# Sinkhorn balancing of both batches in one set of instructions, and attention split into six strands in a written order

## The diff under test

`Streams` keeps small tiles of its own for each batch, and a new stage, `Balance`, balances the matrices of both batches: 300 instructions over 128 elements a partition in the place of 600 over 64. It begins when both batches' exponents are there. `Streams` of either batch is then in two parts, before and after it. `Attend` no longer has ticks; its steps are the ticks of six small stages, for loads of the stacks (`q`), maxima (`m`), their transposes (`t`), scores and exponents with the causal mask (`e`), values (`v`) and outputs (`o`), and `TURNS` names each. The mask now stands in the same tick as its exponent rather than one later. The values wait for the projection's V by themselves, and the scores' loads only for its stores.

```diff
@@ Streams
-        elif self.bal_at <= t < self.gate_at:
-            self.balance(dve, t - self.bal_at)
...
-            dve.wait_ge(self.balanced.sem, self.balanced.at + 6 * self.ITERS)
-            dve.tensor_scalar(g.h_mix[:, :, :], g.h_mix[:, :, :], g.h_gt[:, 1:2], None, ALU.mult).then_inc(done.sem, 1)
+            dve.wait_ge(self.balance.balanced.sem, self.balance.balanced.at + 6 * self.ITERS)
+            dve.tensor_scalar(g.h_mix[:, b, :, :], g.h_mix[:, b, :, :], g.h_gt[self.b][:, 1:2], None, ALU.mult).then_inc(done.sem, 1)
...
-    def balance(self, dve, k):
-        g, n = self.g, self.N
-        byrow = g.h_mix[:, :, :].rearrange("p t (i j) -> p (t i) j", j=n)
-        bycol = g.h_mix[:, :, :].rearrange("p t (i j) -> p t j i", j=n)
+class Balance(Stage):
+    def __init__(self, g, streams):
+        self.g, self.streams, self.steps = g, streams, 6 * Streams.ITERS
+        self.balanced = g.signals.take("h_balanced", self.steps)
+        self.ticks = range(self.steps)
...
+    def dve(self, dve, t):
+        g, n = self.g, Streams.N
+        both = g.h_mix[:, :, :, :].rearrange("p b t m -> p (b t) m")
+        byrow = both.rearrange("p t (i j) -> p (t i) j", j=n)
+        bycol = both.rearrange("p t (i j) -> p t j i", j=n)
         sums, inverse = g.h_m4[:, :], g.h_i4[:, :]
-        if k > 0:
-            dve.wait_ge(self.balanced.sem, self.balanced.at + k)
-        step = k % 6
+        if t == 0:
+            for stage in self.streams:
+                dve.wait_ge(stage.exped.sem, stage.exped.at + 2)
+        else:
+            dve.wait_ge(self.balanced.sem, self.balanced.at + t)
+        step = t % 6
         if step == 0:
             op = dve.tensor_reduce(sums, byrow, AX.X, ALU.add)
         elif step == 2:
-            op = dve.tensor_tensor(byrow, byrow, inverse.unsqueeze(2).to_broadcast([P, NI * n, n]), ALU.mult)
+            op = dve.tensor_tensor(byrow, byrow, inverse.unsqueeze(2).to_broadcast([P, NT * n, n]), ALU.mult)
...
@@ Attend
-    def pe(self, pe, t):
-        for m in self.maxima[t]:
-            self.fill_maxima(pe, m)
-        if 0 <= t < self.all_s:
-            self.fill_scores(pe, t)
-        for og, j in self.values.get(t, ()):
-            self.add_values(pe, og, j)
...
+        if og == 0 and self.project is not None:
+            pe.wait_ge(self.project.v_out.sem, self.project.v_out.at + j // self.project.per_unit + 1)
...
+class Maxima(Stage):
+    def pe(self, pe, t):
+        self.attend.fill_maxima(pe, t)
+    def dve(self, dve, t):
+        self.attend.reduce_maxima(dve, t)
...
+class Scores(Stage):
+    def pe(self, pe, t):
+        self.attend.fill_scores(pe, t)
+    def act(self, act, t):
+        self.attend.exponents(act, t)
+    def pool(self, pool, t):
+        self.attend.mask(pool, t)
...
@@ TURNS, the order of the ticks (first line of each)
-    a2 w2 a2 w6 l w2 a2 w a14 w a w a3 w a2 w a2 w2 a w a10 w a2 w2 a w a2 c2 a c3 w a c a3 w c2 a3 c a c a c a c w2
...
+    w10 m5 q m2 q2 l m t m q m3 e m e t m e m e m2 v e m v e q e v t w2 q e o m2 v m e m v m e2 o m w v e2 w v m w e
...
@@ weave
-                   "a": [all_of(a00)] + [body_of(x) for x in (a01, a10, a11, a20, a21, a30, a31)],
-                   "c": [lead_of(a01)],
...
-                   "s": [all_of(s0), all_of(s1)], "r": [all_of(x) for x in (r20, r21, r30, r31)]}
+                   **{letter: [all_of(part(x)) for x in (a00, a01, a10, a11, a20, a21, a30, a31)] for letter, part in (
+                       ("q", lambda x: x.stacks), ("m", lambda x: x.maxima), ("t", lambda x: x.turns),
+                       ("e", lambda x: x.scores), ("v", lambda x: x.values), ("o", lambda x: x.outs))},
...
+                   "s": [some_of(s0, 0, s0.gate_at), some_of(s1, 0, s1.pre_at), all_of(balance),
+                         some_of(s0, s0.gate_at, s0.ticks[-1] + 1), some_of(s1, s1.pre_at, s1.ticks[-1] + 1)], "r": [all_of(x) for x in (r20, r21, r30, r31)]}
```

More of the change, by code:

```diff
@@ L1059, in __init__ @@
             after = {j: ((j + 1) * self.pairs - 1, 2) for j in range(NI)}
+        self.order = sorted(after, key=lambda j: (after[j][0] + after[j][1], j))
         self.n_m, self.n_u = len(self.max_units), len(self.score_units)
         self.all_m, self.all_s = self.n_m * self.groups, self.n_u * self.groups
[L1062 to L1083, removed]
+        self.pieces = [(og, j) for og in range(self.groups) for j in self.order]
         s = g.signals
@@ L1116, in __init__ @@
         self.fill_probabilities()
+        self.stacks, self.maxima, self.turns = Stacks(self), Maxima(self), Turns(self)
+        self.scores, self.values, self.outs = Scores(self), Values(self), Outs(self)
     def scored_by(self, n):
@@ L1126, in scored_by @@
         return self.before, self.before.groups - SLOTS + n
[L1128 to L1150, removed]
-        for m in self.maxima[t]:
-            self.m_fill[m] = g.banks.fill_pair(self.maxed, m + 1, (self, t))
-        if 0 <= t < self.all_s:
[L1154 to L1158, removed]
     def q_at(self, n, p, half):
@@ L1186, in value_part @@
         return unit, {0: 0, 1: P, 2: p * 2 * P, 3: 0}[j], j * P
-    def sp(self, sp, t):
-        g, a = self.g, self.a
[L1190 to L1233, removed]
@@ L1235, in pe, with load_ones @@
-    def pe(self, pe, t):
-        for m in self.maxima[t]:
-            self.fill_maxima(pe, m)
-        if 0 <= t < self.all_s:
-            self.fill_scores(pe, t)
-        for og, j in self.values.get(t, ()):
-            self.add_values(pe, og, j)
[L1242 to L1245, removed]
+    def load_ones(self, sp):
+        g = self.g
+        if self.before is not None:
+            sp.wait_ge(self.before.scored.sem, self.before.scored.at + self.before.all_s)
+        for half in range(2 if self.split else 1):
+            low = 64 * half + self.rows
+            sp.dma_start(g.ks[low:low + 1, :, :, :].rearrange("r s h t -> r (s h) t"),
+                         g.ones_row.unsqueeze(1).to_broadcast([1, SLOTS * 2, T])).then_inc(self.ones_here.sem, 16)
@@ new lines, in load @@
+    def load(self, sp, n):
+        g, a = self.g, self.a
+        if n == 0 and self.project is not None:
+            for stored in self.project.stored:
+                sp.wait_ge(stored.sem, stored.at + 48)
+        free = self.scored_by(n)
+        if free is not None:
+            stage, group = free
+            sp.wait_ge(stage.scored.sem, stage.scored.at + (group + 1) * stage.n_u)
+        slot, first = (self.base + n) % SLOTS, n * self.hb
+        done = self.stacked[n].sem
+        for half in range(2 if self.split else 1):
+            low = 64 * half
+            step = 2 if self.split else 1
+            sp.dma_start(g.qs[low:low + self.rows, slot, :, :],
+                         self.stack_dram[self.b, first + half:first + self.hb:step, :, :].rearrange("h r t -> r h t"))\
+                .then_inc(done, 16)
+            if a.kv == a.h:
+                sp.dma_start(g.ks[low:low + self.rows, slot, :, :],
+                             self.stack_dram[self.b, a.h + first + half:a.h + first + self.hb:step, :, :]
+                             .rearrange("h r t -> r h t")).then_inc(done, 16)
+            elif a.kv > 1:
+                sp.dma_start(g.ks[low:low + self.rows, slot, 0, :],
+                             self.stack_dram[self.b, a.h + first * a.kv // a.h, :, :]).then_inc(done, 16)
+            elif n == 0:
+                sp.dma_start(g.ks[low:low + self.rows, self.b, 0, :],
+                             self.stack_dram[self.b, a.h, :, :]).then_inc(done, 16)
@@ new lines, in place @@
+    def place(self, sp, n):
+        g = self.g
+        slot, here = (self.base + n) % SLOTS, self.pairs * NI
+        sp.wait_ge(self.m_neg.sem, self.m_neg.at + n + 1)
+        for half in range(2):
+            if self.split:
+                dst = g.qs[64 * half + self.rows:64 * half + self.rows + 1, slot, :, :]
+            else:
+                dst = g.qs[self.rows:self.rows + 1, slot, half:half + 1, :]
+            sp.dma_start(dst.rearrange("o p (i q) -> o (p i) q", q=P),
+                         g.mn[half * here:half * here + here, (self.base + n) % 2, :]).then_inc(self.placed[n].sem, 16)
@@ L1329, in turn_out @@
         mm.then_inc(self.turned.sem, 1)
-    def act(self, act, t):
-        if t in self.takes:
-            self.take(act, self.takes[t])
-        if 0 <= t < self.all_s:
-            self.exponents(act, t)
-        if t in self.turns:
-            self.negate(act, self.turns[t])
     def exponents(self, act, s):
@@ L1351, in fill_probabilities @@
             for u in range(self.n_u):
-                last = max(self.piece[og, j] for j in self.order
+                last = max(self.pieces.index((og, j)) for j in self.order
                            for p in range(self.pairs) if self.value_part(j, p)[0] == u)
@@ L1367, in take, with mask @@
         act.activation(g.ou[:, (self.base + og) % 2, :], g.po[:, :], ACT.Copy).then_inc(self.taken.sem, 1)
[L1369 to L1371 removed]
```

(172 more changed lines are left out.)

107 lines of the change are left out of this document (43 added, 64 removed).

## What the kernel has to compute

```python
def _L0_attn_ref(...):                       # 32 heads of 16, one k/v head; layers 1 to 3: 8, 32, 32 heads
    scores = jnp.einsum('bqhd,bkd->bhqk', q, k1) / jnp.sqrt(jnp.float32(HD))
    scores = jnp.where(causal, scores, -jnp.inf)
    attn = jnp.einsum('bhqk,bkd->bqhd', jax.nn.softmax(scores, axis=-1), v1)
    return attn.reshape(b, t, H * HD) @ wo_w.T + wo_b

def _L1_ffn_ref(x, W_res, W_pre, W_post, ...):
    x_norm = x * jax.lax.rsqrt(jnp.mean(x * x, axis=-1, keepdims=True) + RMS_EPS)
    H_res = sinkhorn_log((x_norm @ W_res.T).reshape(B, T, n, n) + H_res_base)   # 50 iterations
    H_pre  = jax.nn.softmax(x_norm @ W_pre.T + H_pre_base, axis=-1)
    H_post = jax.nn.softmax(x_norm @ W_post.T + H_post_base, axis=-1)
    H_res = (1.0 - g) * I + g * H_res
    y = jnp.einsum('btnc,btn->btc', x_streams, H_pre) @ W_branch
    x_mixed = jnp.einsum('btij,btjc->btic', H_res, x_streams)
    return (x_mixed + jnp.einsum('btc,btn->btnc', y, H_post)).reshape(B, T, nC)

for layer in (0, 1, 2, 3):
    xn = _layernorm(x, axis=-1)
    x = x + attn[layer](xn) * _silu(ffn[layer](xn))
```

## Where the time went without the edit

| | before |
|---|---|
| median of 3 runs | 1330.84 us |
| profiled execution | 1323.33 us, span 1321.3 us |
| TensorE (PE) busy | 1063.8 us, 81% |
| VectorE (DVE) busy | 862.6 us, 65% |
| ScalarE (ACT) busy | 581.8 us, 44% |
| GpSimd (POOL) busy | 328.6 us, 25% |
| mean granted TensorE clock | 0.909 |
| in the chain that ended last | DVE 33%, PE 30%, ACT 5%, DMA 3% |

### Its profile

How to read it: one execution, slowest core, us unless ns; L and a number is a source line. 1 busy time by engine, 2 the same in 40 slices (tenths; PEclk the granted TensorE clock), 3 DMA queues, 4 the chain that set the end, 5 groups by cost and what they waited for, 6 DMA issues and landing times.

```text
span 1321.3 us, 20167 instructions
## 1 busy us (share of the span) xinstructions
PE 1063.8 (81%) x7480; PEld 446.7 (34%) x7480; DVE 862.6 (65%) x1775; ACT 581.8 (44%) x801; POOL 328.6 (25%) x516
## 2 busy tenths in 40 slices
PE   3899999996779677756758666588889987999878
PEld 2444444442234322424323111232223343434424
DVE  5322221003567789989798999957978687757764
ACT  3433333001564643315533366555665666444562
POOL 2145444004653111101121000158310042111230
PEclk9889999997799768878979599788999998999999
DMA  8322220004110001100202000033102111220200
GB/s 314 117 72 72 72 72 0 0 0 104 51 43 17 13 13 31 60 13 15 71 28 79 19 19 19 17 113 111 47 23 82 48 45 34 61 73 29 66 14 32
DMA packets 54901, 69.74 MB, mean 53 GB/s; under 512 B 9526, under 2 KB 43444, under 8 KB 54800
## 3 DMA queue, kind: packets, MB, share of 16 engines
q1 hardware_dynamic: 50828, 58.57, 14.2%
q0 software_dynamic: 3984, 9.98, 2.7%
HBM read 49.45 MB, written 18.82 MB: 52 GB/s over the span
## 4 chain that ended last, share of the span: by engine, by line
DVE 33%; PE 30%; ACT 5%; issue 4%; DMA 3%; SPq 2%; POOL 0%; DVEq 0%; ACTq 0%
DVE w_mx L1402 15%; PE w_banks L667 9%; PE w_po L1317 7%; PE w_banks L1299 4%; PE w_banks L1271 3%; ACT w_pr L1345 2%; PE w_banks L1259 2%; DVE w_region L1867 2%; DVE w_region L1889 2%; PE w_banks L1327 2%; PE w_banks L1553 2%; DMA stack_scratch<-sl_region 1%; DVE w_region L1886 1%; DVE att L1021 1%; DVE w_region L1884 1%
## 5 line engine op out<-in xcount | busy, mean ns | idle before, releaser
L1345 ACT ACTIVATE w_pr<-w_banks 128x1024 f32<-128x1024 f32 (+1 forms) x312 | 313.8, 1014 | 301.9 <-PE w_banks L1299 301.2
L1402 DVE TENSOR_REDUCE w_mx<-w_banks 128x2 f32<-128x1024 f32 (+3 forms) x352 | 373.4, 1082 | 110.0 <-PE w_banks L1271 108.7
L1384 POOL TENSOR_SCALAR_AFFINE_SELECT w_pr<-w_pr 128x512 f32<-128x512 f32 (+1 forms) x184 | 109.2, 595 | 447.0 <-ACT w_pr L1345 446.7
L1299 PE MATMUL w_banks<-w_qs,w_ks 49*128 49x512 f16 (+7 forms) x832 | 134.3, 350 | 64.8 <-ACT w_pr L1345 30.2
L1271 PE MATMUL w_banks<-w_ks,w_qs 48*128 48x512 f16 (+7 forms) x832 | 143.0, 359 | 25.3 <-DVE w_mx L1402 21.8
L78 PE MATMUL f_pp<-xt,sl_region 128*128 128x512 f16 x672 | 149.5, 383 | 2.4 <-POOL sl_region L504 2.4
L1317 PE MATMUL w_po<-w_pr,w_vz 128*17 128x512 f32 (+7 forms) x1152 | 144.2, 538 | 2.1 <-ACT w_ou L1367 2.1
L1259 PE MATMUL w_banks<-mask_half,ident_half 64*128 64x128 bf16 (+1 forms) x768 | 68.6, 259 | 42.9 <-DVE w_mx L1402 25.5
L480 DVE TENSOR_TENSOR sl_region<-sl_region,f_pp 128x512 f32<-128x512 f32 x28 | 19.3, 688 | 120.6 <-ACT sl_region L495 120.6
L78 PEld LDWEIGHTS f_pp<-xt,sl_region 128*128 128x128 f16 x672 | 65.2, 99 | 84.0 <-issue 6.1
L1299 PEld LDWEIGHTS w_banks<-w_qs,w_ks 49*128 49x128 f16 (+1 forms) x832 | 40.8, 99 | 122.1 <-ACT w_pr L1345 55.7
(11 more groups left out here) (223 smaller groups left out, 1487.8 us busy)
## 6 DMA issues: line engine op xcount, KB each, us to landing
stack_scratch<-sl_region SPq DMA_DIRECT2D x102, 128.0 KB
w_qs<-stack_scratch SPq DMA_DIRECT2D x96, 96.0 KB, 2.3
sl_region<-in_L_gu SPq DMA_DIRECT2D x14, 512.0 KB
w_stage<-in_L_w POOLq DMA_DIRECT2D x36, 128.0 KB, 2.4
sl_region<-in_L_down SPq DMA_DIRECT2D x14, 256.0 KB
stack_scratch<-p_qk SPq DMA_DIRECT2D x24, 128.0 KB
w_ks<-stack_scratch SPq DMA_DIRECT2D x32, 96.0 KB, 2.6
bw_stage<-in_L_w SPq DMA_DIRECT2D x4, 640.0 KB, 9.9
```

The costliest lines, as they stand in the source:

```text
L1299: mm = pe.matmul(g.banks.pair_at(f)[:, half, at:at + T - q0], g.ks[base:base + self.rows + 1, k_slot, k_place, j * P:(j + 1) * P], g.qs[ba ...
L1345: act.activation(g.probs.at(self.pr_fill[s])[:, :, 0:width], g.banks.pair_at(self.s_fill[s])[:, :, 0:width], ACT.Exp, scale=self.a.scale). ...
L1384: pool.affine_select(out=diagonal, in_=diagonal, compare_op=ALU.is_ge, fill=0.0, base=0, pattern=pattern, channel_multiplier=-1).then_inc( ...
L1402: dve.tensor_reduce(out, g.banks.pair_at(self.m_fill[m])[:, :, 0:heads * keys].rearrange("q h (p k) -> q h p k", k=keys), AX.X, ALU.max).t ...
```

## A guess before measuring

The prediction took VectorE to be the limit where layer 1's two batches are balanced. It summed 1331 - 60 (balance) + 20 (work moved behind) - 25 (strands) to about 1266 us, 8 times in 10 between 1228 and 1304.

## Measured

The edit saved 4.2% of the run time.

The changed kernel takes 1272.45 us (median of 4 runs, 1270.83 to 1275.08), against 1331.11 us for the kernel before in the same comparison: a ratio of 0.958 with a 95% interval of 0.9548 to 0.9612. It is 58.7 us faster, where 65 us were predicted.

What follows compares the result with a forecast made beforehand.

Steps and rivals of the forecast that it cites:

- VectorE is the limit where the batches are balanced: Layer 1's balancing, 440 to 840 us: VectorE busy 357.16 of 400 us, TensorE only 270.53 at a granted clock of 0.82.
- VectorE is left with about 70 us less: Balance lines: 300 operations with gaps removed, 82 us; wider remaining ones add 10 us for tensor operations, some 2 for reciprocals.
- 0.8 ns for each further element: Balance sums and products: growth from 270 to 424 ns between 64 and 256 elements, so about 50 ns for 64 more.
- 20 ns for the 16 further elements of a reciprocal: Balance reciprocals: 16 more elements were claimed to cost the 100 reciprocals some 2 us in all.
- no less than about 90 us: Joint balance of layer 1: as a chain of dependent operations it cannot take less than about 90 us.
- nine tenths of this saving, some 60 us, come off the time: Balancing stretch: VectorE is busy nine tenths of it, so of about 70 us saved some 60 us show.
- 20 us are lost since work falls behind the balance: Batch 0 waits for batch 1's norm: less work beside the balance, more behind 840 us; a loss of 20 us.
- the place named: The stretch behind 840 us, where TensorE is busy 420.28 of 481 us already and more work was to fall.
- the strands give 25 us: Attention: six strands let maxima, scores and values move singly, cutting waits of 60.8 and 141.9 us behind 840 us; 25 us gained.
- The way to the other side: Joint balance idles TensorE, pushes a batch of layer 2 behind: 80 us back, about 1342 us; slower by over 1%: 0.04.

## Review

### Why the prediction was right, and which of its terms missed

The main cause is the one that the prediction named: the time came off because each of the 300 balance steps is one VectorE operation for both batches and not one for each. With the changed order and strands kept and two operations over 64 elements put back in each step, the kernel took 1325.98 us beside 1326.2 us of the kernel before (ratio 1.0007, 0.9978 to 1.0037), while the changed kernel took 1272.45 us, 58.7 us less than the kernel before beside it. All the difference to the changed kernel lay up to the end of the balance, which is 183.4 us long with narrow operations and 128.2 us with wide ones; behind it the two ran alike. The step for both batches needs both batches' exponents, so it comes with the new order. That order was no faster than the old one with narrow operations in it, but it decides what the wide ones are worth, as the third point says. Whether an order laid for narrow steps of both batches would have gained something is open. Point by point, in the spans of profiled executions (1321.3 us before, 1268.8 after, 52.5 us between them):

- **That VectorE is the limit where the batches are balanced: right for the joint balance, half right for the old order.** In the joint balance it is busy 117.02 of 128.20 us, and TensorE 64.00 us at a granted clock of 0.64. That is a mean between its two levels of 1.2 and 2.4 GHz, after a stretch at 0.91 in which it was busy 96 of 111 us. In the kernel before, VectorE was busy 90% of the balancing stretch too, but work taken out of it there came back only by half.
- **That VectorE is left with about 70 us less: the term was too large; 51.5 us was measured.** The prediction took 0.8 ns for each further element of a sum or product and 20 ns for the 16 further elements of a reciprocal. The reciprocal went from 253 to 353 ns, 6.25 ns an element, which is 10 us for a hundred of them in place of 2. Row sums and products took about 1.05 ns for each further element and the column ones, which step 16 bytes from element to element, 1.75 to 1.77. The 0.8 ns came from two unlike operations: the 270 ns over 64 elements are the column product, with its steps of 16 bytes, and the 424 ns over 256 elements are an attention product without them. Against the row product of 64 elements, 234 ns in the mean, the same 424 ns give 0.99 ns an element. No row stood behind the reciprocal's cost. The prediction also put the joint balance at no less than about 90 us; its operations and gaps took 111.9 us. The section 5.2, Measured stream behaviour on trn2, of the Trainium skill's page Vector Engine (DVE) Microarchitecture Reference gives 1.0417 ns per element for plain operations and 1.73 where one source hops 4 KiB at each element, 1.76 where both do. The trace agrees with the first. Its 1.75 to 1.77 ns are near the second, but for a step of 16 bytes and not of 4 KiB, so that is a neighbouring case and no confirmation. The Trainium skill's page VectorE: DVE Perf Modes, section Walkthrough: the 8-slice pipeline in each mode, says that a reciprocal is an iterated divide with a repeat count of 8; by the trace it costs about 6 times a plain element.
- **That nine tenths of this saving, some 60 us, come off the time: the number was near (56.5 us, from the narrow to the wide operations in the new order), the rule behind it was wrong.** In the old order half of the iterations left out, some 84 us of operations and gaps, brought 41 us, a half and not nine tenths, while VectorE's share of that stretch fell from 90 to 79%. By that half, the 51.5 us would have brought some 25 us in the old order (an estimate). In the new order the balance stands almost alone: there the narrow operations held 57.3 us more of busy time and gaps than the wide ones, and 56.5 us of it was seen in the time, nearly all. A saving taken too large and a share taken too small cancelled, so that the term came out near by luck. Nor does one for one hold for ever: with half of the wide steps left out, 56 us of operations and gaps less brought 40 us.
- **That 20 us are lost since work falls behind the balance: right in kind, too small for the place named.** The changed kernel is 73 us ahead at the end of layer 1 and 37 us ahead at the end of layer 2: 36 us given back, with TensorE busy 235.98 us in that layer's stretch against 196.36 before.
- **That the strands give 25 us: not isolated.** With the narrow operations in the new order, the end of layer 1 was 17 us earlier than in the kernel before (838.1 against 855.2), the end of layer 2 19 us later (1099.2 against 1080.1), and the end 4 us later. So order and strands together gain 17 - 36 + 15 = -4 us in the traces, a loss of 4, and nothing in the times; the prediction had them gain 25 - 20 = 5 us. From the end of layer 2 on, where both have the same work (TensorE 211.91 and 210.23 us busy), the new order takes 222 us against 237. There the waits of ScalarE for scores and of VectorE for maxima fell, from 72.3 to 45.5 and from 35.8 to 23.6 us. With the attentions' steps put at fixed lags from their scores, and nothing else rearranged, the kernel took 1438.35 us; that shows how far the time hangs on the order, but is no price for the strands.
- **The way to the other side, a stretch of serial balancing that leaves TensorE idle and then too much work behind it, was real and was outweighed.** TensorE is idle half of the 128 us, and layer 2 gives 36 us back.

Together 56.5 us from the wide operations and -4 from order and strands make the 52.5 us between the spans. The forecast of 65 us was near the 58.7 us between the medians although most of its terms were off.

### What to carry to other kernels

Where two independent chains of tiny operations run on one engine, one operation over both costs the fixed part once: 64 elements took 219 to 270 ns and 128 took 286 to 382. Take the added cost from an operation of the same kind and the same view, as a reciprocal or a strided view may cost 6 or 1.7 times a plain element. Do not multiply a saving by the engine's busy share: take a part of the work out in each order and see what comes off. With VectorE nine tenths busy in both, a microsecond of its time was worth 0.5 in the old order and nearly 1 in the new one, and there 0.7 once half of the steps were gone.

### What the runs showed of the hardware that was not expected

- A reciprocal over 16 and over 32 elements a partition took 253 and 353 ns: 6.25 ns for each further element, where row sums and products took 1.05 (219 to 286 ns and 224 to 292 ns for 64 more).
- The same sum and the same product over a view that steps four floats at each element took 1.77 and 1.75 ns for each further element (261 to 374 and 270 to 382 ns for 64 more).
- A balance step and an operation that does not depend on it overlap by 0.08 us in the records (median of 299 places in the kernel before); two balance steps of which one waits for the other stand 0.03 us apart (439 places). With the same 600 narrow steps VectorE was busy 19 us more where they stood mostly alone (881.8 us) than where they were mixed with others (862.6 us).
- The time behind the balance was 600.8, 600.6 and 600.5 us in three kernels with the same order, whose balance lasted 128.2, 183.4 and 89.3 us: what stood ahead, and a granted clock of 0.64, 0.60 or 0.73 there, left no trace in what followed.
